# Transposes of the first x tiles moved from the DMA to TensorE, and FFN weights cast to 16 bits in DRAM during attention

**Trace summary.** The page is one execution under the profiler, slowest core; times in us unless marked ns, Lnnn a source line. Parts: engine busy times, 40 slices in busy tenths (PEclk is TensorE's granted clock), DMA queues, the critical chain, the costliest instruction groups (busy, mean ns, idle before and its releaser), DMA issues.

```text
span 1838.6 us, 29559 instructions; the slowest of 8 cores (1797.7 to 1838.6 us)
## 1 busy us (share of the span) xinstructions
PE 1652.5 (90%) x11524; PEld 740.5 (40%) x11524; DVE 999.0 (54%) x1611; ACT 710.1 (39%) x1002; POOL 326.2 (18%) x358
## 2 busy tenths in 40 slices
PE   0079999999999999997918999999999999999998
PEld 0034444444444444443403444444444444444443
DVE  2036778888888888897514353443534344253222
ACT  1026466767676767665602131221313222131111
POOL 2002334444444444444400000000000000000000
PEclk9999999999999999998968999999999999999999
DMA  9923030303030302278894233333334334233102
GB/s 161 121 54 87 18 87 25 93 24 93 25 93 24 93 24 70 64 95 139 169 192 118 92 115 89 109 101 104 114 81 126 103 115 115 92 115 81 58 1 80
DMA packets 140003, 163.58 MB, mean 89 GB/s; under 512 B 77280, under 2 KB 110176, under 8 KB 137568
## 3 DMA queue, kind: packets, MB, share of 16 engines
q1 hardware_dynamic: 134976, 138.63, 29.4%
q0 software_dynamic: 4896, 23.07, 8.3%
HBM read 116.58 MB, written 50.33 MB: 91 GB/s over the span
## 4 chain that ended last, share of the span: by engine, by line
PE 83%; DMA 7%; DVE 5%; issue 3%; ACT 2%; SPq 0%; DVEq 0%; ACTq 0%
PE ps L548 24%; PE ps L528 23%; PE ps L509 12%; PE ps L501 6%; PE ps L413 5%; PE ps L466 5%; DMA xnT_sb<-xn_sb 4%; PE ps L437 4%; PE ps L447 3%; DMA cl_sb<-ctx 2%; DVE neg_sb L617 1%; PE ps L481 1%; PE ps L426 1%; ACT pT_sb L736 1%; DVE neg_sb L620 1%
## 5 line engine op out<-in xcount | busy, mean ns | idle before, releaser
L528 PE MATMUL ps<-x2T_sb,w_sb 128*128 128x512 bf16 x1952 | 425.6, 381 | 42.2 <-ACT ha_sb L772 42.2
L736 ACT ACTIVATE pT_sb<-ps 128x1024 bf16<-128x1024 f32 x320 | 327.0, 1022 | 214.5 <-PE ps L447 171.8
L813 POOL TENSOR_TENSOR pT_sb<-pT_sb,masks_sb 128x512 bf16<-128x512 bf16 (+1 forms) x320 | 307.7, 962 | 566.4 <-ACT pT_sb L736 566.2
L617 DVE TENSOR_REDUCE neg_sb<-ps 128x2 f32<-128x1024 f32 x256 | 311.1, 1215 | 96.4 <-PE ps L413 96.1
L528 PEld LDWEIGHTS ps<-x2T_sb,w_sb 128*128 128x128 bf16 x1952 | 191.6, 98 | 274.8 <-ACT ha_sb L772 42.7
L509 PE MATMUL ps<-xnT_sb,wk_sb 128*128 128x512 bf16 x576 | 149.4, 386 | 99.6 <-DMA xnT_sb<-xn_sb 96.4
L548 PE MATMUL ps<-w2a_sb,hb_sb 128*128 128x512 bf16 x1024 | 226.2, 379 | 0.0
L678 DVE TENSOR_TENSOR f_sb<-ps,b_sb 128x1024 f32<-128x1024 f32 x32 | 39.2, 1225 | 302.2 <-PE ps L548 302.2
L548 PEld LDWEIGHTS ps<-w2a_sb,hb_sb 128*128 128x128 bf16 x1024 | 100.3, 98 | 120.7
L509 PE MATMUL ps<-xnT_sb,wq_sb 128*128 128x512 bf16 (+1 forms) x576 | 133.6, 358 | 16.7 <-issue 8.2
L501 PE MATMUL ps<-wv_sb,xnT_sb 128*128 128x512 bf16 x576 | 146.6, 381 | 1.9 <-ACT qT_sb L754 1.7
(11 more groups left out here) (76 smaller groups left out, 1443.5 us busy)
## 6 DMA issues: line engine op xcount, KB each, us to landing
x_sb<-x SPq DMA_DIRECT2D x64, 512.0 KB, 5.2
ctx<-cx_sb SPq DMA_DIRECT2D x64, 256.0 KB, 2.4
cl_sb<-ctx SPq DMA_DIRECT2D x32, 512.0 KB, 6.5
x<-x_sb SPq DMA_DIRECT2D x32, 512.0 KB, 3.8
xo_sb<-x SPq DMA_DIRECT2D x32, 512.0 KB, 4.9
o<-f_sb SPq DMA_DIRECT2D x32, 512.0 KB, 3.6
w_sb<-w POOLq DMA_DIRECT2D x8, 1024.0 KB, 15.2
w2a_sb<-w POOLq DMA_DIRECT2D x6, 1024.0 KB, 13.5
```

What stands on the lines that cost most here:

```text
L528: mm = pe.matmul(ps_h[n % 4], w1[:, ci * 1024 + e8 * 128:ci * 1024 + e8 * 128 + 128], x2T[:, e8 * 512:e8 * 512 + 512], start=(e8 == 0), st ...
L617: v.reduce_max(nb[:, 2 * p:2 * p + 2], ps_S.rearrange("p (h k) -> p h k", h=2), axis=AX, negate=True)._wait_ge(s_S, pair_no(u, p)).then_in ...
L736: a.activation(pT[u % 2][:, 1024 * p:1024 * p + 1024], ps_T, ACT.Exp)._wait_ge(s_T, pair_no(u, p)).then_inc(s_ex, 1)
L813: g.tensor_tensor(part, part, mask, op=ALU.mult)._wait_ge(s_ex, pair_no(u, p)).then_inc(s_mk, 1)
```

**Timings so far.**

| what | before |
|---|---|
| time, median of 3 runs | 1827.33 us |
| profiled execution, its own time | 1840.14 us |
| its span on the slowest core | 1838.6 us |
| PE / DVE / ACT / POOL busy | 90% / 54% / 39% / 18% of the span |
| TensorE waiting for transposed x, first projection | 96.4 us, once |
| TensorE (first FFN matmul) waiting for an FFN eviction after attention | 42.2 us, once |
| DMA share, 0 to 46, 46 to 96 us | 1.05, 1.15 |
| DMA share, 300 to 400 us (mid-attention) | 0.22 |
| DMA share, 780 to 921 us, 921 to 970 us | 0.82, 0.89 |

**Reference program.**

```python
scale = 1.0 / np.sqrt(D).astype(np.float32)      # D = 64
q = split_heads((hidden_states @ Wq.T + bq) * scale)
k = split_heads(hidden_states @ Wk.T + bk)
v = split_heads(hidden_states @ Wv.T + bv)
ctx = _sliding_window_attn(q, k, v, S)           # |i - j| <= 256, softmax
...
h = jax.nn.relu(jnp.einsum('bsh,hi->bsi', hidden_states, W1) + b1)   # 1024 -> 4096
return jnp.einsum('bsi,ih->bsh', h, W2) + b2                         # 4096 -> 1024
...
x = x + _layernorm(_L0_attn_ref(_layernorm(x, axis=-1), ...), axis=-1)
x = x + _layernorm(_L0_ffn_ref(_layernorm(x, axis=-1), ...), axis=-1)
```

**Change tried.** Tiles 0 to 7 of x are transposed by TensorE: four matmuls against the identity for each half of a tile put it into PSUM, ScalarE copies one half and VectorE the other into `xnT`. The DMA transposes tiles 8 to 35 as before. `turned_x` gives the waits that stand for a whole group, by either way. The refill loads of x tiles 8 to 11 now wait only for the normalisation of the tile whose buffer they take. Two DRAM tensors, `w1b` and `w2b`, are new: during attention, from slot 50 on and every 11 slots, the GpSimd queue casts one block of W1 or W2 into them (16 blocks in all), and the later loads into SBUF read the 16-bit copies.

```diff
@@ -76,8 +76,14 @@
             [(kind, t) for t in tiles for kind in ("ap", "tr")])
 
 
+def turned(n):
+    t0, m = BATCHES[n]
+    return [("pt", t, half) for t in range(t0, t0 + m) for half in range(2)]
+
+
 def prelude():
-    return (norm(0) + norm(1) + norm(2) + kq(0, 0) + norm(3) + kq(0, 1) + kq(0, 2) + kq(1, 0) + kq(1, 1))
+    return (norm(0) + turned(0) + norm(1) + turned(1) + norm(2) + kq(0, 0) + kq(0, 1) + turned(2) + norm(3) +
+            kq(0, 2) + turned(3) + kq(1, 0) + kq(1, 1))
 
 
 PREP = ("a0", "a1", "am", "ax", "b0", "b1", "bn", "st")
@@ -129,6 +135,8 @@
         extra[s0 - 2].append(("ld", 0, k))
         for i, step in enumerate(PREP):
             extra[s0 + 4 + (3 * i + 1) // 2].append((step, 0, k))
+    for i in range(16):
+        extra[50 + 11 * i].append(("cast", i % 2 + 1, i // 2))
     for s, piece in ((270, 6), (273, 7), (288, 4), (290, 5), (292, 0), (294, 2), (308, 1), (309, 3)):
         extra[s].append(("w1", piece))
     for s, piece in ((303, 0), (304, 2), (322, 1), (322, 3)):
@@ -203,6 +211,8 @@
     o_d = nc.dram_tensor("o", [TOK, E], F32, kind="ExternalOutput")
     ctx_d = nc.dram_tensor("ctx", [TOK, E], F32, kind="Internal")
     x2_d = nc.dram_tensor("x2", [TOK, E], F32, kind="Internal")
+    w1b_d = nc.dram_tensor("w1b", [8, 128, 4096], BF16, kind="Internal")
+    w2b_d = nc.dram_tensor("w2b", [8, 128, 4096], BF16, kind="Internal")
 
     top = ARENA
 
@@ -306,6 +316,9 @@
     s_nm = sem("ln1_nmr")
     s_ap = sem("ln1_applied")
     s_xt = [[sem(f"xnT_written{b}_{i}") for i in range(4)] for b in range(3)]
+    s_pt = sem("x_turned")
+    s_ta = sem("xnT_written_by_scalar")
+    s_tv = sem("xnT_written_by_vector")
     s_pj = sem("pj_filled")
     s_ja = sem("pj_emptied_by_scalar")
     s_jv = sem("pj_emptied_by_vector")
@@ -323,6 +336,8 @@
     s_cd = [sem(f"ctx_stored{i}") for i in range(3)]
     s_w1 = [sem(f"w1_loaded{i}") for i in range(8)]
     s_w2 = [sem(f"w2_loaded{i}") for i in range(8)]
+    s_c1 = [sem(f"w1_cast{i}") for i in range(8)]
+    s_c2 = [sem(f"w2_cast{i}") for i in range(8)]
     s_cl = sem("ctx_loaded")
     s_x2 = [sem(f"x2_loaded{i}") for i in range(2)]
     s_p1 = sem("prep_stats")
@@ -387,6 +402,18 @@
 
     def prep_no(s, k):
         return 4 * s + k
+
+    def turned_x(g):
+        return [(s_ta, 4 * g + 4), (s_tv, 4 * g + 4)] if g < 2 else [
+            (s_xt[g % 3][i], 16 * (g // 3 + g % 3 // 2)) for i in range(4)]
+
+    def turn_view(t, half):
+        g, i = divmod(t, 4)
+        return xnT[g][:].rearrange("p (c t) -> p c t", c=8)[:, 4 * half:4 * half + 4, 128 * i:128 * i + 128]
+
+    def turn_bank(t, half):
+        n = t % 2 * 2 + half
+        return ps[:, 512 * n:512 * n + 512]
 
     def x_loaded(t):
         return (s_xe[t - 4], 16) if 4 <= t < 8 else (s_x[t % 4], 16 * max(1, t // 4))
@@ -418,6 +445,16 @@
                             mm._wait_ge(s_mx, pair_no(u, p) - 1)
                         first = False
                 mm.then_inc(s_S, 1)
+            elif kind == "pt":
+                t, half = it[1], it[2]
+                if t >= 2:
+                    pe.wait_ge(s_tv if half else s_ta, t - 1)
+                pe.wait_ge(s_ap, t + 1)
+                for c in range(4):
+                    mm = pe.matmul(turn_bank(t, half)[:, 128 * c:128 * c + 128],
+                                   xn[t % 4][:, 512 * half + 128 * c:512 * half + 128 * c + 128], ident[:],
+                                   start=True, stop=True)
+                mm.then_inc(s_pt, 1)
             elif kind == "mT":
                 u = it[1]
                 n = use[it]
@@ -487,8 +524,8 @@
                     continue
                 g = name[1] // 4 if name[0] == "v" else name[1]
                 if half == 0:
-                    for i in range(4):
-                        pe.wait_ge(s_xt[g % 3][i], 16 * (g // 3 + 1))
+                    for need in turned_x(g):
+                        pe.wait_ge(*need)
                     if name[0] == "k":
                         pe.wait_ge(s_wk[name[2]], 16)
                     elif name[0] == "q":
@@ -608,8 +645,12 @@
                 v.scalar_tensor_tensor(nm[:, i:i + m], mv[:].rearrange("p (i two) -> p i two", two=2)[:, i:i + m, 0],
                                        -1.0, rs[:, i:i + m], op0=ALU.mult, op1=ALU.mult)._wait_ge(
                     s_rs, n + 1).then_inc(s_nm, 1)
-                if n == 0:
+                if n == 2:
                     v.tensor_scalar_mul(bqs[:], bq[:], 0.125)._wait_ge(s_const, 16 * 6).then_inc(s_set, 1)
+            elif kind == "pt" and it[2] == 1:
+                t = it[1]
+                v.tensor_copy(turn_view(t, 1), turn_bank(t, 1).rearrange("p (c t) -> p c t", c=4))._wait_ge(
+                    s_pt, 2 * t + 2).then_inc(s_tv, 1)
             elif kind == "S":
                 u, p = it[1], it[2]
                 nb = neg[:, 24 * (u % 2):24 * (u % 2) + 24]
@@ -721,11 +762,16 @@
             elif kind == "ap":
                 t = it[1]
                 i = t % 4
-                if t >= 4:
-                    g = t // 4 - 1
-                    a.wait_ge(s_xt[g % 3][i], 16 * (g // 3 + 1))
+                if 4 <= t < 12:
+                    a.wait_ge(s_pt, 2 * (t - 4) + 2)
+                elif t >= 12:
+                    a.wait_ge(*turned_x(t // 4 - 1)[i])
                 a.activation(xn[i][:], x_of(t)[:], ACT.Identity, bias=nm[:, i:i + 1], scale=rs[:, i:i + 1])._wait_ge(
                     s_nm, BATCH_OF[t] + 1).then_inc(s_ap, 1)
+            elif kind == "pt" and it[2] == 0:
+                t = it[1]
+                a.copy(turn_view(t, 0), turn_bank(t, 0).rearrange("p (c t) -> p c t", c=4))._wait_ge(
+                    s_pt, 2 * t + 1).then_inc(s_ta, 1)
             elif kind == "mT":
                 u = it[1]
                 a.copy(mT[u % 2][:], ps_J[use[it] % 2])._wait_ge(s_pj, filled[it]).then_inc(s_ja, 1)
@@ -811,21 +857,29 @@
                 part = pT[u % 2][:, 1024 * p:1024 * p + 1024].rearrange("p (h q) -> p h q", h=2)[:, :, a:b]
                 mask = masks[:].rearrange("p (h q) -> p h q", h=2)[:, :, m:m + b - a]
                 g.tensor_tensor(part, part, mask, op=ALU.mult)._wait_ge(s_ex, pair_no(u, p)).then_inc(s_mk, 1)
+            elif it[0] == "cast":
+                k = it[2]
+                src, dst, done = (w1_d, w1b_d, s_c1) if it[1] == 1 else (w2_d, w2b_d, s_c2)
+                g.dma_start(dst[k, :, :], src[k, :, :]).then_inc(done[k], 16)
             elif it[0] == "w1":
                 k = it[1]
+                g.wait_ge(s_c1[k], 16)
                 g.wait_ge(s_pj, filled[w1_free[k]])
-                g.dma_start(w1[:, 4096 * k:4096 * k + 4096], w1_d[k, :, :]).then_inc(s_w1[k], 16)
+                g.dma_start(w1[:, 4096 * k:4096 * k + 4096], w1b_d[k, :, :]).then_inc(s_w1[k], 16)
             elif it[0] == "w2l":
                 k = it[1]
+                g.wait_ge(s_c2[k], 16)
                 g.wait_ge(s_T, pair_no(w2_free[k], 4))
-                g.dma_start(w2a[:, 4096 * k:4096 * k + 4096], w2_d[k, :, :]).then_inc(s_w2[k], 16)
+                g.dma_start(w2a[:, 4096 * k:4096 * k + 4096], w2b_d[k, :, :]).then_inc(s_w2[k], 16)
+        for k in range(4, 8):
+            g.wait_ge(s_c2[k], 16)
         g.wait_ge(s_PV, 8 * NU)
-        g.dma_start(w2a[:, 16384:20480], w2_d[4, :, :]).then_inc(s_w2[4], 16)
-        g.dma_start(w2b[:, 0:4096], w2_d[6, :, :]).then_inc(s_w2[6], 16)
-        g.dma_start(w2b[:, 4096:8192], w2_d[7, :, :]).then_inc(s_w2[7], 16)
+        g.dma_start(w2a[:, 16384:20480], w2b_d[4, :, :]).then_inc(s_w2[4], 16)
+        g.dma_start(w2b[:, 0:4096], w2b_d[6, :, :]).then_inc(s_w2[6], 16)
+        g.dma_start(w2b[:, 4096:8192], w2b_d[7, :, :]).then_inc(s_w2[7], 16)
         for i in range(3):
             g.wait_ge(s_cd[i], 16 * ((NU - 1 - i) // 3 + 1))
-        g.dma_start(w2a[:, 20480:24576], w2_d[5, :, :]).then_inc(s_w2[5], 16)
+        g.dma_start(w2a[:, 20480:24576], w2b_d[5, :, :]).then_inc(s_w2[5], 16)
 
     def sync_program(sp):
         for t in range(4):
@@ -839,8 +893,9 @@
             n = prep_no(s, k)
             if n == 0:
                 sp.wait_ge(s_ap, NKT)
-                for i in range(12):
-                    sp.wait_ge(s_xt[i // 4][i % 4], 16 * ((NGRP - 1 - i // 4) // 3 + 1))
+                for g in range(NGRP - 3, NGRP):
+                    for need in turned_x(g):
+                        sp.wait_ge(*need)
             if n >= 2:
                 sp.wait_ge(s_xs[n % 2], 16 * (n // 2))
                 sp.wait_ge(s_xb, n - 1)
@@ -868,11 +923,13 @@
                 i, g = t % 4, t // 4
                 if i == 0 and g >= 3:
                     sp.wait_ge(s_pj, max(filled[("q", g - 3, 7)], filled[("v", 4 * (g - 3) + 3, 1)]))
-                sp.dma_start_transpose(
-                    xnT[g % 3][:].rearrange("p (c t) -> p c t", c=8)[:, :, 128 * i:128 * i + 128],
-                    xn[i][:])._wait_ge(s_ap, t + 1).then_inc(s_xt[g % 3][i], 16)
+                if t >= 8:
```

(6 more changed lines are left out.)

**Forecast.** Transfers, not TensorE, were taken to bound the kernel where the change acts. 1827 - 55 (start) - 20 (stall after attention) + 7 (casts) gave about 1759 us; predicted 1757 us, range 1732 to 1792 us.

**Effect.** The kernel now needs 4.0% less time.

| what | before | after |
|---|---|---|
| time, median | 1827.65 us | 1759.5 us |
| ratio after / before | | 0.9602, 95% interval 0.9557 to 0.9648 |
| spans of the eight cores, profiled execution | 1797.7 to 1838.6 us | 1750.2 to 1758.2 us |
| first score matmul (attention begins) | 85.6 to 116.7 us, on five cores 111.5 or later | 55.4 to 57.4 us |
| from there to the first FFN matmul after attention | 796.3 to 805.0 us | 794.9 to 803.9 us |

The kernel is 3.7% faster by the medians and 4.0% by the ratio, whose interval holds both. One of the four executions of each kernel ran disturbed and was far longer (2068.1 and 1951.0 us): the medians here are of all four, the ratios and the times of the experiments leave such executions out.

A forecast was written before the change was run, and what follows sets the result against it.

The forecast's parts named there:

- The start, forecast as 55 us: Before attention: without early DMA transposes, first projections around 35 us, some waiting for weights, attention about 55 us earlier.
- The passage to the FFN, forecast as 20 us: After attention: 16-bit weight loads cut the ctx load from 31.46 to about 15 us; 20 us off that stall.
- The casts, charged with 7 us: Mid-attention: sixteen casts about 26 us apart meet DMA transposes with little slack, at a cost of 7 us.
- The way to the other side: Mid-attention: casts delay transposes of six groups 12 to 15 us, TensorE stands 80 us, end about 1832 us; within 2%: 0.09.

**Why the prediction was right.**

The forecast was 1757 us (1732 to 1792), from a sum of 1827 - 55 (start) - 20 (passage to the FFN) + 7 (cost of the casts) = 1759; measured were 1759.5. The places and the causes were right. That the sum met the time this closely is partly luck, since its terms were off by some us each, in both directions.

**What bounds the kernel where it was changed.** The prediction held that two transfers, not TensorE, set the time there: the early transposes by DMA, and the load of the stored ctx behind the FFN weights. Both are shown, and each by undoing the collision alone. In the kernel before, with only the weight loads moved behind the first four transposes, these took 6.3 us in the median in place of 37.4 (the forecast's 27.6 was over six, two of which came later and were quick), and the first projection came at 30.48 us in place of 96.42; two transposes of the second group, beside the released weights, took 28.0 us. With the last four W2 loads held back in the kernel after, the ctx load took 6.6 to 7.8 us in place of 16.1 to 18.3.

**The start, forecast as 55 us.** This is the main cause of the result: transposes by TensorE alone, with the weights loaded as before, measured 0.974 of the time before, about 47 us less (1780.8 and 1793.0 us). Attention began at 54.4 to 58.2 us there, against 111.5 to 116.7 on the five late cores of before: 55 to 61 us earlier. The other three cores had begun at 85.6 to 88.3 and gained 29 to 33. The size was right by two errors that partly cancel. The first projections came at 27.46 us and not at 35, and no wait for weights followed, since the weight loads landed in 20.2 us in place of 45.6. But the way from the first projection to the first score matmul grew from 19.5 to 28.7 us: the second group has to be normalised and turned in between, and some of the matmuls run at the lower clock level (granted clock 0.50 from 46.6 to 50.2 us). The time fell by less than the start because attention grew on the cores that then set it. On the slowest core of the transposes alone attention began 58.2 us earlier than on the same core before, but lasted 808.2 us in place of 797.7, with a gap of 8.4 us and a wait of 2.4 us late in it, and the stall after it was 4.1 us longer.

**The passage to the FFN, forecast as 20 us.** The mechanism was right: 16-bit sources let the weights ahead of the ctx load drain sooner. On the profiled pages the ctx load fell from 31.46 to 16.08 us, as forecast; core by core, the stall fell by 13 to 19 us, a little less than the 20. With the casts alone the time fell to 0.9877 of before, about 22 us, with an interval of 10 to 35, which does not tell 15 from 20. The block loads themselves show why. DMA issues of core 0 from 840 to 900 us with the transposes alone, float32 sources (KB each are those written, median us to landing):

```profile
w2a_sb<-w POOLq DMA_DIRECT2D x4, 1024.0 KB, 13.8
w2b_sb<-w POOLq DMA_DIRECT2D x2, 1024.0 KB, 27.0
```

and of after, the same core and stretch, 16-bit sources:

```profile
w2a_sb<-w2b POOLq DMA_DIRECT2D x4, 1024.0 KB, 7.1
w2b_sb<-w2b POOLq DMA_DIRECT2D x2, 1024.0 KB, 12.7
```

They write the same bytes and read half as many; each lands in about half the time.

**The casts, charged with 7 us.** The charge rested on the transposes of a group having little slack. They had much. A cast does hold up the transposes beside it: in the worst group of the kernel after, two transposes issued at about 381 and 385 us took 20.6 and 20.2 us on core 0 and 12.6 to 16.3 us on the other seven cores, where with no casts no transpose of that stretch (180 to 620 us) took more than 7 us. The issues of core 0 from 379 to 389 us, where a first transpose, issued at 379.3 us, still took 3.4:

```profile
w1b<-w POOLq DMA_DIRECT2D x1, 1024.0 KB, 21.6
...
xnT_sb<-xn_sb SPq DMA_TRANSPOSE x3, 20.2
```

TensorE needed the last of them 15.6 us after its issue, so that it waited 4.9 us on core 0 and not at all on the others. On seven of eight cores attention lasts 794.9 to 798.4 us, against 796.3 to 800.0 before on all cores but core 3, which had a gap. On core 0 it is 6.2 us longer than before. That core is the slowest of after, but by only 2.5 us, so that the casts cost the profiled execution about 2.5 us. With the casts made but not used the times (1776.7 to 1797.6 us) were like those without casts (1780.8 and 1793.0). The DMA share in mid-attention rose from 0.24 (240 to 680 us before) to 0.51 (180 to 620 us after), and the median transpose from 4.4 to 4.8 us.

**The way to the other side** was that each cast would hold up the transposes of six groups by 12 to 15 us and TensorE would stand 80 us in total. Delays of that size came in one group; elsewhere in that stretch no transpose that met a cast took more than 10.4 us, and the slack took up all but 4.9 us on one core. At the start there was no such slack: 16 weight loads, issued at 17 to 34 us, landed 48 to 50 us after issue in the median, and TensorE had no work until four transposes had come through beside them.

The Trainium skill, "DMA: Bandwidth & Descriptors", section "Queues, rings and completion order", says that each DMA engine takes turns between the queues that have work for it, a packet at a time. That fits what the held weights showed, 28.0 us for a transpose beside the backlog of weight loads against 6.3 us with most of it held back, though no run here looks at single packets. "Advanced Engine Details and Errata" of the Trainium skill, section "X-Bar Transpose (TRN2)", calls transposes by DMA as fast as regular transfers. The measurement differs, by the time from issue to landing: in mid-attention before, a transpose of 256 KB took 4.4 us, a store of as many bytes of ctx 2.3 and a load of twice as many of x 4.7; beside the weights (12 to 70 us) a transpose took 37.4 us, a load of 512 KB of x 27.5.

**What to carry to other kernels.**

Read a slow transfer together with what is queued beside it: the early transposes were slow only beside a backlog of weights. Moving the backlog (1801.9 us, one execution) freed the first group and delayed the second; taking the transposes off the DMA (1780.8 and 1793.0 us) freed the start. Bytes that must be cast can be cast early, where the DMA engines have room (a share of 0.24 here), so that the loads at the narrow place move half as much; but what is held back from one waiting transfer is met by the next, so look at the whole chain before counting the gain. Before charging for a delay, read from the trace how long after its issue a transfer is needed. Where cores differ at the start, add up one core before and after, and count the time by the slowest of each.

**What the runs showed that was not expected.**

The cores of the kernel before fall into two sets at the start: three wait 66.4 to 69.4 us for the first transposed group and five 92.1 to 97.6 us, in the same program. In the kernel after all eight begin attention within 2.0 us of each other. Why the three were quicker stays open.

With float32 sources single cores show a gap in TensorE late in attention, for which the profile names no releaser ("issue"): 8.2 us before, 8.4 us with the transposes alone, 12.0 us with the W2 loads held in that kernel. With 16-bit sources the longest is 2.5 us. On the slowest core with the transposes alone, the DMA share from 730 to 860 us was 0.85; after, it was 0.49. The DMA records give a hint. Inside each of these three gaps lies one 16 KB transfer of the queue that the profile calls "instruction", and TensorE goes on 1.4 to 1.9 us after its end. Core 3 before, 831 to 840 us (packets, MB, share of the engines):

```profile
q8 instruction: 1, 0.02, 2.8%
```

These three transfers took 4.1, 2.3 and 4.3 us, where the median of the 99 on core 3 before is 1.1. So TensorE may have waited for its own instructions, held up by the weight loads; the records do not say whose instructions they are, and no run tests it.

With float32 sources and the transposes by TensorE, TensorE also waited 2.4 to 5.8 us for DMA transposes of the FFN's input late in attention on single cores. In three executions of these kernels (1793.0, 1797.6 and 1800.0 us) one core was 12 to 19 us behind the next; the kernel after ran from 1759.1 to 1759.7 us. These executions have no profile, so where that core lost its time is open.
